# A linear-attention and mixture-of-experts layer: the first two expert tiles begun inside the last attention period, and a new order of the engines' steps

### What is the reference?

```python
# x: 8 sequences x 512 tokens x 128
def attention(x):                      # linear attention, 16 heads of 8, 32 features
    q, k, v = split(x @ w_qkv)         # per head
    q_proj = elu1(q @ proj); k_proj = elu1(k @ proj)     # elu1(x) = x+1 if x>0 else exp(x)
    kv = k_proj.T @ v                  # per sequence and head
    z = 1 / (q_proj @ k_proj.sum(tokens) + 1e-8)
    return ((q_proj @ kv) * z) @ w_out + b_out
x = layernorm(x + attention(x))
def ffn(x):                            # 8 experts, 2 per token
    scores = l2norm(x @ Wp.T) @ l2norm(sim).T / temperature
    top2, probs = top_k(scores, 2), softmax(of the two)
    return sum over the two of probs * (gelu(x @ W1[e] + b1[e]) @ W2[e] + b2[e])
x = layernorm(x + ffn(x))
```

### What does the change do?

In TensorE's period, `values(s+1)`, `transpose_sums(s)` and `keys(s+1,0,0)` move from the next period to in front of `transpose_x2(r)`; the gate follows `keys(s,0,1)`, and `rank(q)` comes behind two `queries`. VectorE does `normalize_heads(r,0)` ahead of `top_two(q)`, and `mask_key_values(s)` ahead of `norm_rows(r)`; ScalarE does `take_sums` ahead of `take_x2`. In the last period tiles 0 and 1 are begun: `transpose_tile(0)`, `up(0)`, `transpose_tile(1)` on TensorE, `take_tile` and `take_w1` on VectorE. The slots then start at 2, and the rest of sequences 6 and 7 is laid over slots 2 to 12; the numerators of sequence 7 run in one row in slot 2, the third and fourth tile first. The lists, pads and the blending of sequence 6 come two slots later. The rings are longer. GpSimd's order behind its loop changes. In the prologue, TensorE starts with six matmuls on a zeroed tile (`squares`), `keys(0,0,..)` come before `values(0)`, and the idle transposes in between are gone; VectorE and ScalarE are reordered to suit.

```diff
-    XR = 16
-    YR = 12
+    XR = 20
+    YR = 16
...
-    PE_TAIL = {0: "gate6_num", 1: "num", 2: "attnT", 3: "rank6_mix", 6: "x2T", 7: "gate7", 10: "rank7"}
-    ACT_TAIL = {1: "squares6", 2: "attnT", 4: "tanh6", 6: "x2T", 7: "squares7", 10: "tanh7"}
-    DVE_TAIL = {1: "guard6_heads", 2: "heads_top6", 3: "route6_stats", 5: "rows", 8: "guard7", 9: "top7", 10: "place7",
-                18: "weigh7"}
-    LIST_AT = (11, 12, 13, 14, 15, 16, 17)
-    PADS_AT = 15
-    Y_EARLY = 5
-    C_AT = {0: 47, 1: 51, 2: 55, 3: 59, 4: 63, 5: 67, 6: 71}
+    PE_TAIL = {4: "attnT", 5: "rank6_mix", 8: "x2T", 9: "gate7", 12: "rank7"}
+    ACT_TAIL = {2: "squares6", 4: "attnT", 6: "tanh6", 8: "x2T", 9: "squares7", 12: "tanh7"}
+    DVE_TAIL = {3: "heads_guard6", 4: "top6", 5: "place6", 6: "stats7", 7: "rows", 10: "guard7", 11: "top7",
+                12: "place7", 20: "weigh7"}
+    LIST_AT = (13, 14, 15, 16, 17, 18, 19)
+    PADS_AT = 17
+    Y_EARLY = 4
+    C_AT = {0: 47, 1: 51, 2: 55, 3: 59, 4: 63, 5: 67, 6: 73}
...
             first_choice(SEQS - 2, (2, 3))
             scatter_y(0)
             scatter_y(1)
-            second_choice(SEQS - 2, (0,))
             root_norm(SEQS - 1)
-            second_choice(SEQS - 2, (1, 2, 3))
+            second_choice(SEQS - 2, range(T))
+            first_choice(SEQS - 1, range(T))
             scatter_y(2)
-            first_choice(SEQS - 1, range(T))
             scatter_y(3)
-            scatter_y(4)
             second_choice(SEQS - 1, range(T))
-            for i in range(NT + 14):
...
             def numerators(s, t):
-                if t == 0:
+                if t == (0 if s + 1 < SEQS else 2):
...
+                if i == 0:
+                    pe.wait_ge(s_relu, 4 * (SEQS - 1) + 3)
+                wait_if(pe, s_tT_sb, i)
...
+                if i == 0:
+                    pe.wait_ge(s_relu, 4 * SEQS)
...
+                if i == 1:
+                    pe.wait_ge(s_attn, 2 * SEQS - 1)
...
                 for _ in range(n):
-                    nc.tensor.transpose(bank[:, 0:P], ident[:, :], ident[:, :])
+                    nc.tensor.matmul(bank[:, 0:P], squares[:, 0, :], squares[:, 0, :], start=True, stop=True)
+            pe.wait_ge(s_warm, 1)
+            keep_warm(6, B[0])
             pe.wait_ge(s_const, 10)
-            keep_warm(4, B[0])
             pe.wait_ge(s_in_qkv, 32)
             for i in range(2):
                 mm = nc.tensor.transpose(B[6][:, cols(i)], wqkv_raw[:, cols(i)], ident[:, :])
             mm.then_inc(s_wqkT_ps, 1)
+            keep_warm(2, B[0])
             transpose_x(0)
             pe.wait_ge(s_wqkT, 1)
             pe.wait_ge(s_proj_bd, 1)
             for i in (1, 0):
                 nc.tensor.matmul(B[7 if i else 5], wqkT[:, i, :], proj_bd[:, :, :].rearrange("p h f -> p (h f)"),
                                  start=True, stop=True).then_inc(s_fold, 1)
+            pe.wait_ge(s_fold_lo, 1)
+            keys(0, 0, 0)
+            keys(0, 0, 1)
             values(0)
-            keep_warm(6, B[0])
-            pe.wait_ge(s_fold_lo, 1)
-            for i in range(2):
-                for j in range(2):
-                    keys(0, i, j)
+            keys(0, 1, 0)
+            keys(0, 1, 1)
             pe.wait_ge(s_in_gate, 64)
             pe.wait_ge(s_sim, 5)
             nc.tensor.transpose(B[6][:, 0:P], wp_raw[:, :], ident[:, :])
...
             sum_keys_values(0, 0)
             queries(0, 1, 1)
             sum_keys_values(0, 1)
-            pe.wait_ge(s_cols, 1)
-            nc.tensor.matmul(B[7][:, 0:E], wp_raw[:, :], simT[:, :], start=True, stop=True).then_inc(s_gfold, 1)
+            def fold_gate():
+                pe.wait_ge(s_cols, 1)
+                nc.tensor.matmul(B[7][:, 0:E], wp_raw[:, :], simT[:, :], start=True, stop=True).then_inc(s_gfold, 1)
+            values(1)
+            transpose_sums(0)
+            keys(1, 0, 0)
             for s in range(1, SEQS):
                 r, q = s - 1, s - 2
-                values(s)
-                transpose_sums(r)
-                if s == 1:
-                    pe.wait_ge(s_gw, 2)
+                pe.wait_ge(s_kv_bd, s)
+                keys(s, 0, 1)
                 if q >= 0:
+                    if s == 2:
+                        pe.wait_ge(s_gw, 2)
                     gate(q, 0)
                     gate(q, 1)
-                keys(s, 0, 0)
+                else:
+                    fold_gate()
+                    pe.wait_ge(s_gw, 1)
                 numerators(r, 0)
-                keys(s, 0, 1)
                 numerators(r, 1)
                 keys(s, 1, 0)
                 numerators(r, 2)
                 keys(s, 1, 1)
                 numerators(r, 3)
+                queries(s, 0, 0)
+                queries(s, 0, 1)
                 if q >= 0:
                     rank(q)
-                queries(s, 0, 0)
-                queries(s, 0, 1)
+                else:
+                    pe.wait_ge(s_gw, 2)
                 transpose_attn(r)
                 mix_heads(r)
                 if s + 1 < SEQS:
...
                 queries(s, 1, 0)
                 sum_keys_values(s, 0)
                 queries(s, 1, 1)
+                if s == SEQS - 1:
+                    transpose_tile(0)
                 sum_keys_values(s, 1)
+                if s + 1 == SEQS:
+                    up(0)
+                    transpose_tile(1)
+                if s + 1 < SEQS:
+                    values(s + 1)
+                transpose_sums(s)
+                if s + 1 < SEQS:
+                    keys(s + 1, 0, 0)
...
                 transpose_x2(r)
...
-            for i in range(NT + 2):
+            for i in range(2, NT + 2):
...
-                if at == "gate6_num":
-                    transpose_sums(SEQS - 1)
-                    gate(SEQS - 2, 0)
-                    gate(SEQS - 2, 1)
-                    numerators(SEQS - 1, 0)
-                    numerators(SEQS - 1, 1)
-                if at == "num":
-                    numerators(SEQS - 1, 2)
-                    numerators(SEQS - 1, 3)
...
+                if i == 2:
+                    gate(SEQS - 2, 0)
+                    gate(SEQS - 2, 1)
+                    for t in (2, 3, 0, 1):
+                        numerators(SEQS - 1, t)
...
             nc.scalar.activation(wq_hi[:, :], B[5], ACT.Copy).then_inc(s_fold_hi, 1)
             exps(0, 0)
             exps(0, 1)
+            exps(0, 2)
+            take_x(1)
+            exps(0, 3)
             act.wait_ge(s_cols_ps, 1)
             nc.scalar.activation(simT[:, :], B[6][:, P:P + E], ACT.Copy).then_inc(s_cols, 1)
             nc.scalar.activation(w1_sb[:, :, F:CW], B[6][:, P + E:P + E + E * CH].rearrange("p (e c) -> p e c", e=E),
                                  ACT.Copy).then_inc(s_b1_cols, 1)
             nc.scalar.activation(gate_w[:, 0:D], B[6][:, 0:D], ACT.Copy).then_inc(s_gw, 1)
-            exps(0, 2)
-            take_x(1)
-            exps(0, 3)
-            act.wait_ge(s_gfold, 1)
-            nc.scalar.activation(gate_w[:, D:GW], B[7][:, 0:E], ACT.Copy).then_inc(s_gw, 1)
...
             for s in range(1, SEQS):
                 r, q = s - 1, s - 2
+                take_sums(r)
                 if q >= 0:
                     take_x2(q)
-                take_sums(r)
                 if q >= 0:
                     square_norms(q)
                 exps(s, 0)
+                if s == 1:
+                    act.wait_ge(s_gfold, 1)
+                    nc.scalar.activation(gate_w[:, D:GW], B[7][:, 0:E], ACT.Copy).then_inc(s_gw, 1)
...
                     take_x(s + 1)
                 exps(s, 3)
             load_table(ACT.Gelu)
+            take_sums(SEQS - 1)
             take_x2(SEQS - 2)
-            take_sums(SEQS - 1)
...
+            nc.vector.memset(squares[:, 0, :], 0.0).then_inc(s_warm, 1)
...
             nc.vector.tensor_reduce(kv_mask[:, :], head_mask[:, :].rearrange("p (c j) -> p j c", c=FC), AX.X, ALU.add)\
                 .then_inc(s_kv_mask, 1)
             x_low(0)
+            dve.wait_ge(s_fold_hi, 1)
+            nc.vector.tensor_tensor(wk_lo[:, :], B[7], wk_hi[:, :].bitcast(F32), ALU.subtract).then_inc(s_fold_lo, 1)
+            dve.wait_ge(s_fold_hi, 2)
+            nc.vector.tensor_tensor(wq_lo[:, :], B[5], wq_hi[:, :].bitcast(F32), ALU.subtract).then_inc(s_fold_lo, 1)
...
             features(0, 1)
             features(0, 2)
             x_low(1)
-            features(0, 3)
             dve.wait_ge(s_kv_mask, 1)
             mask_key_values(0)
+            features(0, 3)
             for s in range(1, SEQS):
                 r, q = s - 1, s - 2
                 take_values(s)
                 if q >= 0:
                     guard_norms(q)
+                normalize_heads(r, 0)
+                if q >= 0:
                     top_two(q)
-                normalize_heads(r, 0)
                 features(s, 0)
...
                 features(s, 2)
                 if s + 1 < SEQS:
                     x_low(s + 1)
```

(21 more changed lines are left out.)

97 lines of the change are left out of this document (46 added, 51 removed).

### Where does the old version spend its time?

One profiled execution on the slowest core, in us unless ns is written; L12 is line 12 of the kernel. 1 busy time (PEld: TensorE's weight loads), 2 busy tenths in 40 slices (PEclk: granted clock), 3 DMA queues, 4 the chain that ended last, 5 costly groups with the idle time before them and its releaser, 6 DMA issues.

```text
span 326.2 us, 8830 instructions
## 1 busy us (share of the span) xinstructions
PE 287.1 (88%) x2550; PEld 256.0 (78%) x2550; DVE 214.1 (66%) x820; ACT 191.9 (59%) x511; POOL 173.4 (53%) x201
## 2 busy tenths in 40 slices
PE   5989899898989989897998999999999999999700
PEld 3768597776859677684887989999999999999700
DVE  1464768587785878867457576545545478888861
ACT  4475657565565656556335746565665566788842
POOL 2300215646476464657617567777765556677740
PEclk9999999999999999999879999999999999999955
DMA  5990101002121000340101123243330444554240
GB/s 153 335 262 4 34 3 58 27 26 60 33 66 34 27 28 29 93 98 27 42 2 41 53 76 101 79 121 94 108 102 34 142 129 134 161 177 149 88 162 32
DMA packets 23552, 27.92 MB, mean 86 GB/s; under 512 B 4248, under 2 KB 16580, under 8 KB 23506
## 3 DMA queue, kind: packets, MB, share of 16 engines
q1 hardware_dynamic: 19186, 18.82, 20.2%
q0 software_dynamic: 4320, 8.53, 7.4%
HBM read 16.17 MB, written 11.62 MB: 85 GB/s over the span
## 4 chain that ended last, share of the span: by engine, by line
PE 46%; issue 19%; POOL 16%; DVE 7%; DMA 5%; ACT 2%; DVEq 1%; POOLq 1%; SPq 1%; ACTq 0%
PE pair L704 16%; POOL routed_rows L381 10%; PE pair L724 8%; PE bank L724 8%; POOL rs L362 4%; PE bank L563 3%; PE pair L696 2%; POOL inv_norm L366 2%; DMA expert_rows<-y_sb,xt 1%; PE pair L494 1%; PE bank L636 1%; DMA x_tok<-in_L_attn_x_dram 1%; PE bank L606 1%; PE pair L496 1%; PE pair L495 1%
## 5 line engine op out<-in xcount | busy, mean ns | idle before, releaser
L856 ACT ACTIVATE h<-pair,w_t 128x128 f32<-128x128 f32 x284 | 81.2, 369 | 58.3 <-PE pair L704 58.3
L381 POOL DMA_INDIRECT routed_rows<-x,slot_of x64 | 65.1, 1018 | 56.1 <-issue 49.4
L404 POOL DMA_INDIRECT expert_rows<-y_sb,xt x71 | 71.9, 1013 | 36.3 <-DVE y_sb L1197 22.3
L704 PE MATMUL pair<-xtT,w_t 128*128 128x128 f32 x568 | 77.5, 280 | 1.2 <-DVE w_t L1188 1.2
L704 PEld LDWEIGHTS pair<-xtT,w_t 128*128 128x128 f32 x568 | 70.6, 196 | 2.0 <-DVE w_t L1188 1.8
L775 ACT ACTIVATE expo<-pair 128x1024 f32<-128x1024 f32 x32 | 32.8, 1026 | 33.5 <-PE pair L496 33.5
L1188 DVE COPY w_t<-w_sb 128x516 f32 x71 | 32.9, 463 | 24.7 <-issue 24.3
L724 PE MATMUL pair<-w_sb,h 128*128 x288 | 38.8, 279 | 0.4 <-ACT h L856 0.4
L724 PE MATMUL bank<-w_sb,h 128*128 x280 | 37.0, 275 | 0.0
L724 PEld LDWEIGHTS pair<-w_sb,h 128*128 128x128 f32 x288 | 35.8, 196 | 0.6 <-issue 0.6
L563 PEld LDWEIGHTS bank<-kv_bd,q_feat 128*128 128x128 f32 x256 | 32.9, 191 | 2.7 <-issue 0.3
(11 more groups left out here) (186 smaller groups left out, 472.9 us busy)
## 6 DMA issues: line engine op xcount, KB each, us to landing
xt<-routed_rows SPq DMA_DIRECT2D x71, 66.0 KB, 1.9
yb<-expert_rows SPq DMA_DIRECT2D x7, 512.0 KB
x_tok<-in_L_attn_x_dram SPq DMA_DIRECT2D x8, 256.0 KB, 3.0
w_sb<-in_L_ffn_W_dram SPq DMA_DIRECT2D x1, 2048.0 KB, 9.5
out_dram<-z SPq DMA_DIRECT2D x7, 256.0 KB, 2.1
expert_rows<-y_sb,xt POOLq DMA_INDIRECT x71, 2.3
routed_rows<-x,slot_of POOLq DMA_INDIRECT x64, 2.4
routed_rows<-pad_rows SPq DMA_DIRECT2D x8, 66.0 KB
```

The source lines that it names most:

```text
L381: pool.indirect_dma_start(out=xs_dram, out_offset=bass.IndirectOffsetOnAxis(ap=slot_of[:, s, t, k:k + 1], axis=0), in_=x2[:, s * T + t, :] ...
L404: pool.indirect_dma_start(out=y_dram, out_offset=bass.IndirectOffsetOnAxis(ap=xt_u[:, i % XR, D:D + 1], axis=0), in_=y_sb[:, i % YR, :], i ...
L704: mm = nc.tensor.matmul(B[i % 2][:, cols(c)], w1_t[:, i % WR, cols(c)], xtT[:, i % 2, :], start=True, stop=True)
L856: ins = nc.scalar.activation(h[:, i % 2, cols(c)], B[i % 2][:, cols(c)], ACT.Gelu, bias=w1_t[:, i % WR, F + c:F + c + 1])
```

### What were the times without the change?

| | |
|---|---|
| median of 3 runs | 329.66 us (327.44 to 330.8) |
| profiled execution | 328.07 us, of it span 326.2 us |
| TensorE busy | 287.1 us, 88% of the span |
| VectorE, ScalarE, GpSimd busy | 214.1, 191.9, 173.4 us |
| mean granted TensorE clock | 0.967 of full speed |

### What did the forecast say?

Two equal chains, TensorE's and a GpSimd-VectorE loop, bound a period at 19.07 us. Terms -5.4 - 0.8 - 3.7 - 5.5 + 0 + 0.6 = -14.8 took 328.07 to 313.3; forecast 313.5 us, range 309 to 319.

### What happened to the run time?

Run time went down by 4.1%.

The changed kernel takes 315.86 us (median of 4 runs, 315.44 to 316.28) against 329.83 us before: a ratio of 0.9587, 95% interval 0.9533 to 0.9641. The prediction was 313.5 us, 309 to 319. The profiled execution took 316.21 us, with a span of 314.47; before, the span was 326.23, so the traces have 11.8 us to account for where the prediction's sum had 14.8. The medians differ by 14.0 us, since the profiled execution of the kernel before was one of its quicker ones (mean granted clock 0.967, where most of its timed executions had 0.955 to 0.960).

The account below looks back on a forecast made before the run.

Parts of the forecast that it names:

- Two chains of equal length: Attention periods: TensorE's chain and the GpSimd-VectorE loop both take 19.07 us; shortening both gives 18.12, -5.4 us over periods 3 to 7.
- Rival (1): Attention periods: TensorE becomes the bound, periods take about 17.5 us, total 310.5 us; chance 0.12.
- Period 2: Attention period without a scatter chain: new order gives about 17.7 us, -0.8 us, between -0.4 and -1.4.
- Prologue: Before the first attention: earlier keys, no kv_t stall and matmul warm-up give -3.7 us, bounds -2.4 to -4.2.
- Last period and slots 0 to 8: Last attention period and first tile slots: clock dip gone, -3.2, and less TensorE idle time, -2.3; together -5.5 us.
- with the clock kept: Last period and slots 0 to 8: -5.5 us if the clock does not fall again, -2.3 if it does.
- rival (2): Last period: the clock falls again at sequence 7's row of numerators; 3.2 us come back, total 316.7 us; chance 0.2.
- Rival (3): Periods: inv_norm slows beside VectorE's division of the heads, 0.64 us in each of five, total 316.7 us; chance 0.07.
- Rival (4): Periods: second numerators arrive after inv_norm, top_two still ends the loop, periods stay 19.07, total 318.3 us; chance 0.06.
- Rival (5): Slots 2 to 12: clock drops at the numerators and stays at half, slower than before, 335 us if 43 us; chance 0.02.
- Slots 9 to 72: Main tile slots: TensorE work stays, idle time may go or double; 0 us, within -1 and +1.5.
- End: After the last take_y: blend(6) starting two slots later lengthens the end by 0.6 us, 0 to +1.2.

Follow-up runs that it names:

- one scatter: Changed kernel with one second_choice scatter instead of two ahead of root_norm on GpSimd in the periods, the other three behind it: 313.39 us, ratio 0.9511.
- the one with long rings: Kernel before the change with only the rings lengthened, to 20 tiles and 16 results: 329.89 us, ratio 0.9985.
- `transpose_x2` first: Changed kernel with transpose_x2 again ahead of values, transpose_sums and the first keys in every period but the last: 320.48 us, ratio 0.9763.
- `down(0)` between: Changed kernel with down(0) in slot 2 between the numerators of tiles 2, 3 and those of tiles 0, 1: 314.72 us, ratio 0.9572.
- blending in slot 71: Changed kernel with the blending of the seventh sequence starting in slot 71 instead of 73: 314.99 us, ratio 0.9545.
- old warm-up: Changed kernel with four identity transposes behind the constants in place of six zero-tile matmuls and two more ahead of the first x: 316.79 us, ratio 0.963.
- shorter waits: Changed kernel with, in the last period, queries(7, 1, 1) ahead of sum_keys_values(7, 0) and take_w1(1) ahead of take_tile(1): 314.11 us, ratio 0.9517.
- heads behind top_two: Changed kernel with normalize_heads(r, 0) behind top_two(q) again on VectorE: 322.92 us, ratio 0.9818.
- all together: Changed kernel with one scatter ahead of root_norm, down(0) between the numerators, slot 71 blending and the two moves of the shorter waits: 310.96 us, ratio 0.9424.
- the three kernels with a short ring: Changed kernel with 16 tile and 12 result buffers: 330.39 us; only tiles back to 16: 331.03 us; only results back to 12: 322.78 us.

### Why was the prediction right, and where its sizes were off?

**Two chains of equal length, and -5.4 for periods 3 to 7.** Right: undoing either half costs 0.95 or 1.2 us a period, and the loop is 18.03 to 18.09 us, predicted 18.12. 0.9 us are missing: 0.1 is the cut at 50.59, and 0.8 are there because one period in five took 19.15: the loop goes through a DMA's landing, which was taken as constant. That the late landing passes 1:1 into the period and is absorbed when one scatter is moved shows the loop itself. (The slices of the earlier trace rows, read as 8 to 9, are 7 in the 19th and the 38th; nothing rests on that.) Rival (1), TensorE as the bound at 17.5, was wrong: TensorE's work is 17.65 and not the 17.44 that the earlier trace rows gave, so the predicted idle of 0.7 us was 0.41. But the next bound is nearer than either figure: the loop through the second `numerators` and VectorE, at 17.91 us just 0.15 below GpSimd's, which the prediction did not walk to its end. It had the second `numerators` right (A + 12.8, measured 12.9) and left VectorE some 0.5 us of wait for `inv_norm`, where 0.03 was left.

**Period 2**, -0.62 for -0.8, within its bounds.

**Prologue**, -3.78 for -3.7: the first `keys` at 8.90, no stall for `kv_t`. The warm-up's share was taken as 0.9 (2.8 from the order alone) and measured 0.7 to 1.3. That the sum fits to 0.1 is in part luck: the first A comes at 32.06 and 31.28 us in the two traces of the old order and at 27.7 to 28.3 in the new one, so the term lies between -3.0 and -4.4.

**Last period and slots 0 to 8**, -3.71 for -5.5: the step that was mis-sized is "with the clock kept". Of rival (2) the event came and at half the price: 3.4 us at half clock, 1.7 us, where the rival put all 3.2 back, since the dip of before was twice as long (7 us; 13.7 in the other trace of the old order, the one with long rings). The idle time was sized well, 2.50 us in all for 2.4: `up(0)` 1.00 for 1.1, `up(1)` 0.84 for 0.4. But `up(0)` was released by ScalarE's relu and not by the `w_t` that the prediction named; with `queries(7, 1, 1)` moved forward `w_t` is next, and only 0.25 us shorter.

**What lets the clock fall** was argued in rival (2) from the row of 36-column matmuls (3.7 us of them, not 3.3). The traces do not bear that out as a cause by itself. Stretches of 3.4 us at half clock, added up from half-microsecond windows between the prologue and the last tile, in one execution of each kernel:

| Kernel | where the clock fell, us | row of four `numerators` |
|---|---|---|
| changed | 153.5 | at 150.0 |
| `transpose_x2` first | nowhere | whole |
| one scatter | 151.5 | whole |
| `down(0)` between | nowhere | broken |
| blending in slot 71 | 120.5, 154.5 | whole |
| old warm-up | 122.5 | whole |
| shorter waits | 84 | whole |
| heads behind top_two | 105.5, 126, 146.5 | whole |
| all together | nowhere | broken |

Other executions of a kernel need not fall alike: those of `down(0)` between took 313.62 to 316.29 us, with mean clocks of 0.974 down to 0.968. The whole row was followed by a fall three times in seven, and not in the three kernels with a short ring either. What the traces do show is waits: every fall in a period stands 1 to 3 us behind a wait of TensorE of 0.5 to 1.6 us ahead of `transpose_attn`. Nine of the fifteen such waits in all kernels of the new order have one, and none of the shorter waits (0.25 to 0.47 us) has. But the kernel with `transpose_x2` first waits 1.57 us six times, at another place of the period, and its clock never falls. So in these traces no fall in a period came without such a wait, and six such waits came without a fall; what decides is open, for the periods as for the slots.

**Rival (3)**, a slower `inv_norm` beside the heads: no, 1.05 us in period 7, 1.05 to 1.07 in periods 3 to 7. **Rival (4)**: no, the heads end at 133.60, before `inv_norm` at 133.63, but only just. **Rival (5)**, slower than before: no.

**Slots 9 to 72**, +0.19 for 0, is right for a reason that the prediction only half had. It moved `scatter_y(4)` behind `second_choice(7)` and booked nothing, with the rings as a side remark and +1.5 at most. The cover is those rings: without the longer one for tiles the term is +15, and the change as a whole is worth nothing. The scatter should have been followed to the buffer that it frees, and from there down SyncE's list to the pads.

**End**, +0.62 for +0.6; the two slots are 0.52 of it.

### What carries over to other kernels?

Where two chains bound a loop at equal length, look for a change to both, and price each against the next bound. That bound need not be an engine's busy time: walk the next-longest chain all the way round, across engines (here 17.91 us, where TensorE alone had 17.65). When a step is moved later on one queue, follow the buffer that it frees to whoever waits for it, and then to all that stands behind that waiter: here four more buffers decided about 15 us. A loop that goes through a DMA's landing inherits every late landing; a place or two of slack on the issuing engine takes that away.

### What was not expected of the hardware?

**A scatter that lands late while instructions are fetched.** The `iota` behind the fourth `first_choice` scatter waits 1.38 to 1.43 us for its landing in most periods. In period 6 it waited 2.05 to 2.48 in eleven of the twelve kernels of the new order (1.38 with the heads behind top_two). DMA traffic of the changed kernel, 104 to 112 us, by queue (packets, MB, share of 16 engines):

```profile
q0 software_dynamic: 115, 0.22, 8.2%
q8 instruction: 1, 0.02, 0.7%
q14 instruction: 1, 0.01, 0.2%
```

The fetch on q14 starts 1.65 to 1.68 us behind the issue of that scatter in ten of the eleven and 2.09 behind it in the changed kernel, and nowhere in its flight in the twelfth. Of the landings with a wait over 1.6 us in periods 4 to 7 all but one have a fetch on one of the two queues in the flight. Against it, fetches that start 2.04 to 2.33 us behind the issue came twelve times in periods 3 and 4 of all traces without a late landing, so the changed kernel's own case is the weakest. The two go together; that the fetch is the cause was not tried, since nothing here moves it by itself.

**A clock of 1.00 that isn't measured.** A window over the first microseconds reads a granted clock of 1.00 with either warm-up, while the fold takes 3.62 us in one and 2.38 in the other. The trace has no clock record there: the first begins at 9.83 us with the old warm-up and at 6.96, within the fold, in the changed kernel. Ahead of it the durations tell the rate.
